# Two result stores of each group move from the SyncE queue to the ACT queue in a three-stage graph kernel

## The edit

The stores of `o` and `z` are no longer issued by SyncE but by ACT, at the head of the step in which it handles the group five later. ACT waits for `hop_ready` and `dense_ready` of the group, and then issues both stores; the last five groups are stored behind the loop. SyncE's programs for layers 1 and 2 lose the stores and their waits. In SyncE's layer 2 the stores used to be issued eight groups behind the step's index load (five behind its `inputs`).

```diff
--- before.py
+++ after.py
@@ -467,23 +467,12 @@
                     sp.dma_start(both(i, s, TILES + HALF, 2 * TILES), flat3(b["xd"][s][:, :, :])).then_inc(
                         b["rows_saved"][s], 16)
 
-            def save_results(b, i, s):
-                g = SLOTS * i + s
-                hold(b["dense_ready"], g + 1)
-                hold(b["hop_ready"], g + 1)
-                v, r = dense_rows(out, 1 if b is L[0] else 2, i, s)
-                sp.dma_start(v, flat3(b["o"][s][0:r, :, :])).then_inc(b["dense_stored"][s], 16)
-                sp.dma_start(grp(hop1 if b is L[0] else hop2, i, s), flat3(b["z"][s][:, :, :])).then_inc(
-                    b["hop_stored"][s], 16)
-
             def step1(i, s):
                 record(b, i, s)
                 if before(i, s):
                     inputs(b, *before(i, s))
                 if before(i, s, SAVE) and not late(*before(i, s, SAVE)):
                     save_rows(b, *before(i, s, SAVE))
-                if before(i, s, STORE):
-                    save_results(b, *before(i, s, STORE))
 
             def look(i, s):
                 hold(q["hot_ready"], (SLOTS * i + s) - SLOTS + 1)
@@ -495,14 +484,11 @@
             for s in range(SLOTS):
                 look(0, s)
             after_last(lambda i, s: save_rows(b, i, s), SLOTS)
-            after_last(lambda i, s: save_results(b, i, s), STORE)
 
             def later2(i, s):
                 inputs(q, i, s)
                 if before(i, s, SAVE - 1) and not late(*before(i, s, SAVE - 1)):
                     save_rows(q, *before(i, s, SAVE - 1))
-                if before(i, s, STORE):
-                    save_results(q, *before(i, s, STORE))
 
             def step2(i, s):
                 if not (isinstance(i, int) and i == 0):
@@ -532,10 +518,7 @@
             for s in range(SLOTS):
                 sp.wait_ge(q["rows_saved"][s], 32)
                 slots3(0, s)
-            for g in range(GROUPS - GATHER - STORE, GROUPS - SAVE):
-                save_results(q, *divmod(g, SLOTS))
             after_last(lambda i, s: save_rows(q, i, s), SLOTS)
-            after_last(lambda i, s: save_results(q, i, s), SAVE)
             for s in range(SLOTS):
                 sp.wait_ge(b["rows_saved"][s], 32 * uses(s))
                 sp.wait_ge(q["rows_saved"][s], 32 * uses(s))
@@ -941,9 +924,21 @@
                     A(flat3(b["z"][s][:, :, :]), b["pZ"][:, 0:TILES * D],
                       ACT.Relu if layer == 1 else ACT.Copy).then_inc(b["hop_ready"], 1)
 
+                def save_results(i, s):
+                    g = SLOTS * i + s
+                    act.wait_ge(b["hop_ready"], g + 1)
+                    act.wait_ge(b["dense_ready"], g + 1)
+                    settle(act)
+                    v, r = dense_rows(out, layer, i, s)
+                    act.dma_start(v, flat3(b["o"][s][0:r, :, :])).then_inc(b["dense_stored"][s], 16)
+                    act.dma_start(grp(hop1 if layer == 1 else hop2, i, s), flat3(b["z"][s][:, :, :])).then_inc(
+                        b["hop_stored"][s], 16)
+
                 def step(i, s):
                     g = SLOTS * i + s
                     lo = 0 if layer == 1 else TILES
+                    if before(i, s, STORE):
+                        save_results(*before(i, s, STORE))
                     sums_of_squares(b, lo, g, lambda: evacuate(*before(i, s)) if before(i, s) else None)
                     if before(i, s, RESULT + 1):
                         stores(*before(i, s, RESULT + 1))
@@ -961,7 +956,10 @@
 
                 turns(act, step, 9)
                 evacuate(*LAST)
-                after_last(stores, RESULT + 1)
+                for n in range(STORE):
+                    if n > STORE - RESULT - 2:
+                        stores(*divmod(GROUPS + n - STORE, SLOTS))
+                    save_results(*divmod(GROUPS + n - STORE, SLOTS))
 
             def scaled(i, s):
```

## The program it belongs to

```python
edge_index = jnp.stack([src, dst])
h = jnp.maximum(_layernorm(x, axis=-1), 0.0)
x = x + _L0_gnn_ref(h, edge_index, W1, b1, W2, b2)      # two GCN layers
h = jnp.maximum(_layernorm(x, axis=-1), 0.0)
x = x + _L1_gnn_ref(h, edge_attr_64, edge_index, ...)   # one PNA layer: mean, min, max, std
return x
# _gcn_conv: h = x @ W; segment_sum(h[src], dst) + b
```

## Where the time went without the edit

| | before |
|---|---|
| time, median of 3 | 2779.81 us (2774.86 to 2781.89) |
| profiled execution, span | 3568.2 us |
| its own time beside the timed runs | 788 us longer |
| PE, DVE, POOL busy | 71%, 57%, 57% of the span |
| ACT busy | 35% of the span |
| SyncE's queue (q1) | 338,296 packets, 211.75 MB |
| ACT's queue (q10) | 1,830 packets, 0.38 MB |

### Profiler output for the unedited kernel

One profiled execution on the slowest core, in us unless ns is written; L12 is line 12 of the kernel. 1 busy time (PEld: TensorE's weight loads), 2 busy tenths in 40 slices (PEclk: granted clock), 3 DMA queues, 4 the chain that ended last, 5 costly groups with the idle time before them and its releaser, 6 DMA issues.

```text
span 3568.2 us, 58667 instructions
## 1 busy us (share of the span) xinstructions
PE 2534.4 (71%) x13974; PEld 2159.8 (61%) x13974; DVE 2048.9 (57%) x5194; ACT 1250.9 (35%) x4516; POOL 2030.2 (57%) x1970
## 2 busy tenths in 40 slices
PE   3666666666666777777777778577777777777776
PEld 2444444454445777776777777556666666666665
DVE  5555555455556655555555555566666566666664
ACT  2333333333332222222222222454544454544443
POOL 4555555555654555555555555566666666666664
PEclk9767777768777777777777777688888888887888
DMA  2222222223323334343334343533333333333331
GB/s 76 78 73 75 78 77 78 75 80 80 83 75 77 71 78 77 77 77 77 77 77 76 75 77 87 105 73 79 80 77 76 78 80 75 79 75 79 79 79 32
DMA packets 402891, 274.25 MB, mean 77 GB/s; under 512 B 195179, under 2 KB 350976, under 8 KB 402749
## 3 DMA queue, kind: packets, MB, share of 16 engines
q1 hardware_dynamic: 338296, 211.75, 21.2%
q0 software_dynamic: 62720, 61.61, 12.6%
q10 hardware_dynamic: 1830, 0.38, 0.1%
HBM read 184.08 MB, written 92.13 MB: 77 GB/s over the span
## 4 chain that ended last, share of the span: by engine, by line
another core or an unknown queue 29%; DVE 21%; issue 20%; PE 16%; ACT 7%; SPq 4%; DVEq 1%; DMA 1%; ACTq 0%; POOL 0%; POOLq 0%
PE ps L687 12%; DVE ps L1231 3%; DVE S L1181 3%; DVE hot L1216 2%; DVE st L1159 2%; ACT sq L917 2%; DVE hot_hi L1206 2%; DVE big L1347 1%; ACT ms L973 1%; PE ps L857 1%; PE ps L870 1%; DVE st L1167 1%; DVE hot_lo L1205 1%; DVEq L72 1%
## 5 line engine op out<-in xcount | busy, mean ns | idle before, releaser
L599 POOL DMA_INDIRECT x<-hop,slots x784 | 790.1, 1008 | 685.9 <-DVE slots L1235 401.4
L917 ACT ACTIVATE sq<-xc 128x64 f32<-128x64 f32 x1176 | 284.2, 243 | 1248.4 <-DVE xc L1161 1069.5
L599 POOL DMA_INDIRECT x<-in_x_dram,rec x376 | 375.0, 997 | 435.9 <-DMA rec<-rec_d 305.8
L603 POOL DMA_INDIRECT out_dram<-z,sidx x392 | 450.2, 1149 | 281.0 <-DVE z L1373 155.5
L687 PE MATMUL ps<-table_hi,hot 128*128 128x196 f16 x1568 | 453.7, 337 | 196.5 <-DVE slots L1235 185.0
L687 PE MATMUL ps<-w,S 65*128 65x64 f32 x1568 | 393.1, 405 | 272.9 <-ACT z L941 218.9
L687 PEld LDWEIGHTS ps<-w,S 65*128 65x128 f32 x1568 | 383.9, 328 | 307.0 <-issue 283.7
L687 PE MATMUL ps<-table_lo,hot 128*128 128x196 f16 x1568 | 452.4, 337 | 3.5 <-issue 3.5
L599 POOL DMA_INDIRECT xd<-in_x_dram,rec x376 | 380.4, 1012 | 115.0 <-issue 114.7
L1231 DVE SCALAR_TENSOR_TENSOR ps<-iota_hi,rec,ps 128x196 f32<-128x196 f16 x392 | 141.5, 422 | 445.9 <-remote 431.9
L687 PEld LDWEIGHTS ps<-table_hi,hot 128*128 128x128 f16 x1568 | 220.0, 140 | 235.0 <-issue 177.8
(11 more groups left out here) (201 smaller groups left out, 5013.7 us busy)
## 6 DMA issues: line engine op xcount, KB each, us to landing
hop<-z SPq DMA_DIRECT2D x196, 128.0 KB
x<-xboth_d SPq DMA_DIRECT2D x98, 256.0 KB
masks<-masks_d SPq DMA_DIRECT2D x98, 256.0 KB
x<-in_x_dram SPq DMA_DIRECT2D x195, 128.0 KB
out_dram<-o SPq DMA_DIRECT2D x195, 128.0 KB
kp<-masks_d SPq DMA_DIRECT2D x196, 64.0 KB
xboth_d<-x SPq DMA_DIRECT2D x98, 128.0 KB
xboth_d<-xd SPq DMA_DIRECT2D x196, 64.0 KB
```

What stands on the lines that cost most here:

```text
L599: pool.indirect_dma_start(dest, None, table, bass.IndirectOffsetOnAxis(ap=index.bitcast(U32), axis=0)).then_inc(done, 16)
L603: pool.indirect_dma_start(table, bass.IndirectOffsetOnAxis(ap=index.bitcast(U32), axis=0), source, None, bounds_check=N - 1, oob_is_err=Fa ...
L917: ins = A(b["sq"][:, k, :], b["xc"][:, k, :], ACT.Square, accum_out=b["st"][:, 1, k:k + 1])
```

## Measured

New time over old: 1.0038, so close to no change.

| | before | after |
|---|---|---|
| time, median of 7 | 2780.11 us (2773.01 to 2782.41) | 2792.95 us (2781.32 to 2795.5) |
| ratio to before, 95% interval | | 1.0038 (1.0022 to 1.0054) |
| profiled execution, span | 3568.2 us | 2791.1 us |

The change makes the kernel slower, by 0.4%: 10.6 us by the ratio (6 to 15), 12.8 us by the two medians. The two profiles can't be compared as they stand: the execution profiled before was 788 us longer than its timed runs, and the one after was not.

A forecast was written before the change was run, and what follows sets the result against it. The prediction took late index loads, held back by SyncE's stores, to hold up GpSimd in both layers. Its sum was 2780 - 31 = 2749 us, with nothing for the third stage; it predicted 2750 us, range 2665 to 2830.

The forecast's parts named there:

- a ring of SyncE, GpSimd and VectorE: Layers 1 and 2: SyncE loads a group's indices, GpSimd gathers its rows, VectorE normalises them; stores hold the index loads back.
- the gather at 717.12: Timeline before the change: an index load issued at 714.62 was said to let the gathers begin at 717.12.
- a tenth of the 305.8 us: GpSimd's wait for index loads before its first layer's gathers: a tenth real and removable, about 31 us.
- The suspicion that the idle time belonged to the profiled execution: VectorE's 453.5 us idle before the residual sum and much of the index wait look tied to the 788 us longer execution.
- the wait for z: SyncE's wait inside the result stores, 149.4 us, 47 times: it holds the index loads back, and the change removes it.
- The two issues on ACT: Stores issued by ACT: 0.02 and 0.71 us, under 1 us per group, hidden in about 6.4 us idle per group.
- The way to the other side: VectorE waits for o's slot before each residual sum, 0.3 us for 196 groups: about 2840 us; chance of slower 0.28.
- one group later and not two: Stores on ACT: forecast to leave about two groups later, still more than a group before the slot is written again.
- The third stage: The stage after the two layers, left alone by the change: counted as nothing in the sum.

## Looking back

### Why the prediction was wrong

The prediction was 2750 us, 30 us faster; the kernel became 10.6 us slower (ratio 1.0038, 1.0022 to 1.0054).

**What bounds layer 1.** The prediction called the two layers a ring of SyncE, GpSimd and VectorE, in which late index loads held GpSimd up. Such waits stand in the profiled execution, which was 788 us longer than the timed ones. In a second profile of the same kernel, 2782.0 us long, GpSimd waits 26.8 us for index loads, 25.5 us of it once; otherwise it gathers without a pause. It is the limit, and it had nothing to gain from earlier loads. The first profile gave a sign of it: six gathers of about 1.0 us with 0.30 us between them are 7.8 us per group, where VectorE's instructions for a group of layer 1 fill about 6 us and TensorE's 7.4 us (392.8 us busy while 318 gathers, 53 groups, ran). One row had also been misread: the gather at 717.12 was taken to start because its index load, issued at 714.62, had come, but the row itself says that the wait ended with VectorE's `xc`.

**The term that failed.** The sum had one term: a tenth of the 305.8 us for which GpSimd waited for index loads was to be real and removable, about 31 us. In the undisturbed profile GpSimd waits 26.8 us for them, and 26.4 us after the change: 0.4 us went away. What the change costs, the gathers that VectorE holds, was not in the sum. The suspicion that the idle time belonged to the profiled execution was right, and should have been carried to the end: with those waits gone, the engine without idle time was to be sought, and the change asked what it does to that one.

**The order of things on SyncE.** That the wait for z (the sums of a group's edges), which stands ahead of the stores, held the loads back was right: SyncE waits 125.9 us for z in layer 1 before and not at all after. But the wait had kept the loads out of the way. Without it the dense rows and the mask are loaded while gathered rows land. The landing, from the end of a group's last gather of rows to VectorE's first step on them, takes 2.04 us in place of 1.82, so VectorE works that much later beside GpSimd's unbroken sequence, and gathers begin at other places of VectorE's sequence: 32 of 443 begin in the first 0.9 us of the scan and take 1.50 us on average, where it was 4 of 450, and a free gather takes 0.94. Against that, fewer meet `xc`, the step ahead of the scan: 41 in place of 69. The mean over all gathers of the steady part rises from 1.028 to 1.049 us. For 98 groups of six that is 12 us; the kernel is 10.6 us slower by the ratio and 12.8 us by the medians (2792.95 - 2780.11).

**The main cause, shown.** The loss is made by SyncE's missing wait in layer 1. With the change in layer 1 alone the ratio is 1.0033 (1.0018 to 1.0047), in layer 2 alone 0.9998 (0.9985 to 1.0012); with the stores on ACT in both layers and SyncE's two waits put back in layer 1 it is 0.9999 (0.9985 to 1.0014). The second queue itself costs nothing that can be measured, and gains nothing. The Trainium skill (DMA: Bandwidth & Descriptors, "Issuing engines are not separate DMA queues") says that transfers of all issuers run on the same 16 engines and that a second issuer saves only sequencer time; the last of these ratios agrees in that the second issuer alone changed nothing, and no run here shows which engines carried the transfers.

**What is shown less well.** That the later landing sets the position of VectorE against GpSimd is read from the traces, one of each kernel: in the four kernels whose time is that of before (the kernel before, the stores of layer 2 alone moved, SyncE's waits kept, and the stores on SyncE but a group later), the landing is 1.66 to 1.83 us, the mean gather 1.020 to 1.038 us, and VectorE's last one-hot of layer 1, taken as its end, starts at 812 to 822 us; in the two slower ones (after the change, and the stores of layer 1 alone moved) it is 2.04 to 2.06 us, 1.049 to 1.050 us and 829 us. With the scan replaced by an addition, after the change, the landing was 2.17 us, the mean gather still 1.050 us and the end of layer 1 826 us, so the scan is not needed for the loss in layer 1; the whole kernel took 2781.6 us in that one execution, too few to say what its time is. No run changed the landing alone, and which of the loads delays it was not tried.

**What was right.** The two issues on ACT are hidden, as said: they take 0.34 and 0.39 us, and with SyncE's waits put back the ratio of 0.9999 leaves nothing for them. ACT's idle time before its squares, 964.2 us after and 953.8 us before in like executions, had room. The way to the other side that the prediction named, VectorE waiting until the buffer of `o` has been stored, did not come: its idle time ahead of `o` is 21.8 us, before 24.2 us. The store is issued 16.4 us behind the writing of `o`, in place of 9.3 us: one group later and not two. It lands in 1.8 us, and `o` is written again 15.8 us behind the issue. The third stage, which the change leaves alone, was left out of the sum with reason, and with the stores of layer 2 alone moved the ratio is 0.9998.

### What to carry to other kernels

When the profiled execution is much longer than the timed ones, leave its idle times aside: add up for each engine, per step, the durations of its instructions and the pauses that stand between them even when nothing is waited for, and look for the engine that has no time left. Without the pauses TensorE would have looked like the bound here (531 us of 600, GpSimd 463), and it is GpSimd. A wait that bounds nothing may still be what keeps transfers apart; before taking it away, see what the transfers behind it will run beside. And when the bounding engine never waits, look at its mean duration per instruction before and after: the loss here was seen only there.

### What the runs showed of the hardware

An indirect gather of 128 rows takes GpSimd 0.94 us, and 0.30 us lie between two. After the change it takes up to 1.8 us in the steady part of layer 1 when it meets certain instructions of VectorE, and then ends at a fixed distance behind them, 0.75 to 0.76 us behind the end of the scan, 0.81 to 0.83 us behind that of `xc` or of the bias addition. The Trainium skill (SBUF — State Buffer, "SBUF: two separate sides") tells of one port pair that VectorE and GpSimd share, held for a whole instruction, also by a VectorE operation with two inputs in SBUF against a GpSimd operation that reads SBUF. The trace agrees for the scan, for `xc` and for the bias addition, all with two such inputs. Beside the one-hots, with one wide tensor input each, most gathers are free: 71 that begin 1.75 to 2.0 us behind `xc` before the change take only 4 ns more than a free one on average. But not all are: in the kernel without the scan, a gather that began 0.17 us ahead of a one-hot (501.79 us, 1.40 us long) ended 0.82 us behind that one-hot's end. At which point of a gather an instruction of VectorE holds it is not shown.
